# Order of TensorE's queue in a scan stage: side products ahead of the sums over states

**Profile.** The page is one execution under the profiler, slowest core; times in us unless marked ns, Lnnn a source line. Parts: engine busy times, 40 slices in busy tenths (PEclk is TensorE's granted clock), DMA queues, the critical chain, the costliest instruction groups (busy, mean ns, idle before and its releaser), DMA issues. The chain is left out here.

```text
span 2349.2 us, 36183 instructions
## 1 busy us (share of the span) xinstructions
PE 1894.8 (81%) x14410; PEld 1244.4 (53%) x14410; DVE 1314.4 (56%) x1742; ACT 1025.2 (44%) x1787; POOL 732.2 (31%) x464
## 2 busy tenths in 40 slices
PE   2798698788689688889888986788888886887877
PEld 1476466467367266667666762444443441545445
DVE  4643643643554587998989952655555542434434
ACT  5455555455445455464555532344444433222122
POOL 0155055056056165676556750211100000000000
PEclk9999699699699698998999996989989777665676
DMA  5000000000000100000000000000000000000000
GB/s 204 5 1 6 5 1 6 5 1 1 9 2 1 54 1 1 1 1 1 1 1 1 1 28 1 2 2 2 2 1 2 1 2 0 1 5 4 0 4 4
DMA packets 4827, 21.65 MB, mean 9 GB/s; under 512 B 656, under 2 KB 1808, under 8 KB 3216
## 3 DMA queue, kind: packets, MB, share of 16 engines
q1 hardware_dynamic: 4688, 19.63, 2.3%
HBM read 18.58 MB, written 1.05 MB: 8 GB/s over the span
## 5 line engine op out<-in xcount | busy, mean ns | idle before, releaser
L1468 POOL TENSOR_TENSOR mb_hc<-mb_st,mb_cr 128x1024 f32<-128x1024 f32 x128 | 315.5, 2472 | 211.3 <-DVE mb_st L1558 209.3
L1558 DVE TENSOR_TENSOR_SCAN mb_st<-mb_da,psum 128x1024 f32<-128x1024 f32 x128 | 290.3, 2279 | 44.6 <-PE psum L1247 26.6
L1271 PEld LDWEIGHTS psum<-mb_hc,pack_const 128*128 128x128 f32 x2048 | 268.0, 205 | 7.8 <-issue 4.3
L1271 PE MATMUL psum<-mb_hc,pack_const 128*128 128x128 f32 x2048 | 268.6, 288 | 0.0
L1130 POOL TENSOR_TENSOR ffn_hl<-ffn_h,ffn_hh 128x512 fp32r<-128x512 f32 x128 | 164.8, 1289 | 139.7 <-ACT ffn_hh L1034 139.5
L1247 PE MATMUL psum<-mb_dg,mb_dut 64*128 64x256 f32 x1024 | 153.6, 420 | 54.6 <-DVE mb_st L1558 51.0
L913 POOL TENSOR_TENSOR moe_hl<-moe_h,moe_hh 128x512 fp32r<-128x512 f32 x64 | 82.6, 1316 | 338.3 <-ACT moe_hh L902 338.3
L1075 DVE SCALAR_TENSOR_TENSOR ffn_h<-psum,pack_ffn,ffn_s 128x512 f32<-128x512 f32 x128 | 95.7, 751 | 156.0 <-ACT ffn_s L1044 151.2
L1384 ACT ACTIVATE mb_da<-mb_dt,decay 128x512 f32<-128x512 f32 x256 | 169.3, 711 | 0.1
L1247 PEld LDWEIGHTS psum<-mb_dg,mb_dut 64*128 64x128 f32 x1024 | 95.5, 196 | 104.8 <-issue 81.5
L1330 ACT ACTIVATE mb_cr<-psum 128x512 f32<-128x512 f32 x128 | 75.8, 592 | 147.8 <-PE psum L1256 147.4
(11 more groups left out here) (370 smaller groups left out, 4046.6 us busy)
## 6 DMA issues: line engine op xcount, KB each, us to landing
landed<-pack_experts_dram SPq DMA_DIRECT2D x8, 1024.0 KB, 8.1
pack_cross<-pack_cross_dram SPq DMA_DIRECT2D x1, 3086.0 KB, 10.3
pack_setup<-pack_setup_dram SPq DMA_DIRECT2D x1, 1313.0 KB, 6.7
Xin<-xT_dram SPq DMA_DIRECT2D x5, 256.0 KB, 3.0
pack_last<-pack_last_dram SPq DMA_DIRECT2D x1, 1088.5 KB, 5.5
out_dram<-tokens SPq DMA_DIRECT2D x4, 256.0 KB, 2.2
pack_mamba<-pack_mamba_dram SPq DMA_DIRECT2D x1, 894.0 KB, 8.6
pack_const<-pack_const_dram SPq DMA_DIRECT2D x1, 631.5 KB, 3.9
```

Of the source, the lines that this page charges most:

```text
L1271: ins = matmul(k.ps[6 + t][:, p * PAIR:(p + 1) * PAIR], w["ident"], parts[:, :, t, n, :], start=False, stop=i >= 2 * SLOTS - GN and n == G ...
L1468: nc.gpsimd.tensor_tensor(four(hC[:, u % STR, :]), four(st[:, u % STR, :]), by, ALU.mult).then_inc(read, 1)
L1558: nc.vector.tensor_tensor_scan(st[:, u % STR, :][:, way], a[:, way], x[:, way], 0.0, ALU.mult, ALU.add).then_inc(ran, 1)
```

**Old kernel.**

| what | value |
|---|---|
| time, median of 3 runs | 2350.57 us (2349.83 to 2357.49) |
| time of the profiled execution | 2351.39 us |
| its span in the profile | 2349.2 us |
| first and last start of a scan | 807.4 us, 1384.5 us |
| TensorE products busy, whole span | 1894.8 us (81%) |
| VectorE busy, whole span | 1314.4 us (56%) |
| scans on VectorE | 128 of 2279 ns, 290.3 us |
| products by C on GpSimd | 128 of 2472 ns, 315.5 us |
| sums over states on TensorE | 2048 products, 268.6 us |
| between 870 and 1400 us, by windows from 880 to 1400: VectorE busy | 441.2 of 520 us |

**Reference program.**

```python
def _selective_scan(u, dt, A, Bm, Cm, Dp, z):
    def step(h, inp):
        dt_l, u_l, B_l, C_l = inp
        h = jnp.exp(dt_l[..., None] * A) * h + (dt_l * u_l)[..., None] * B_l[:, None, :]
        return (h, jnp.einsum('bdn,bn->bd', h, C_l))
    ...
    y = jnp.moveaxis(ys, 0, -1) + Dp[None, :, None] * u
    return y * jax.nn.silu(z)

def _mamba_dir(xz, conv_w, conv_b, x_proj_w, dt_proj_w, dt_proj_b, A_log, Dp):
    x, z = jnp.split(xz, 2, axis=1)
    x = jax.nn.silu(_causal_conv(x, conv_w, conv_b))
    x_dbl = jnp.einsum('bdl,ed->bel', x, x_proj_w)
    ...
    dtv = jax.nn.softplus(jnp.einsum('brl,dr->bdl', dtv, dt_proj_w) + dt_proj_b[None, :, None])
    return _selective_scan(x, dtv, -jnp.exp(A_log), Bm, Cm, Dp, z)
```

**Patch.** The call of `add(u - 2)` in TensorE's loop moves from behind the replication to the end of the loop's body, behind the side products of the same step. Nothing else is changed; the instructions, their operands and their waits are the same.

```diff
                 if 0 <= u + GN < UNITS:
                     replicate(u + GN)
-                if 0 <= u - 2 < UNITS:
-                    add(u - 2)
                 if q < PH:
                     if s == 3:
                         project(q)
...
                     if c + 1 < NCH and s >= 12:
                         enter(("x0", "x1", "z0", "z1")[s - 12], c + 1)
+                if 0 <= u - 2 < UNITS:
+                    add(u - 2)
```

**After the run.** Faster: a run takes 0.69% less time than it did.

The changed kernel takes 2336.14 us (median of 6 runs, 2331.82 to 2345.10) against 2352.94 us before (6 runs, 2348.76 to 2357.49): ratio 0.9931, 95% interval 0.9907 to 0.9955. It is faster by 0.7%.

A forecast was written before the change was run, and what follows sets the result against it. VectorE was taken to pace much of a scan-stage phase, TensorE the steps entering the next chunk. 2350.6 us less 14 (projection) and 3 (second rate), plus 3 (late operands), gave 2337 us, range 2323 to 2347 us.

The forecast's parts named there:

- The copy of the projection: Scan stage, step 3: the projection goes ahead of the sums, its copy comes about 2 us sooner in seven phases, 14 us.
- Where the sums had run slowly: Step 3 after TensorE idled, sums taking 3.62 us: the projection would run slowly instead, so still 2 us counted.
- VectorE has a scan and the splitting to do behind the copy: VectorE after the projection's copy: a scan already fed and the splitting, so later sums should not hold it.
- The second of the two rate products of a phase: VectorE's wait in three phases, 7.0 us in all: sums of 1.95 us leave its front, part returns, 3 us gained.
- The cost of late operands: TensorE's queue: output and turn products, whose operands come late, hold the sums behind them; 3 us taken off.
- GpSimd hardly waits for the sums, so their delay is hidden: GpSimd's waits for sums, 1.0 us in all before: the sums' own delay is hidden.
- The strongest way to the other side: Two rates, two turns a phase block TensorE up to 1.95 us each, feeds come later; near 2359 us; slower given 0.06.

**Why the prediction was right, and which terms were off.**

**The main cause.** VectorE takes its work in order and stood waiting for the copy of the projection, 31.8 us in seven phases, because the sums of an older unit were ahead of the projection in TensorE's queue. With the whole change that wait is 18.1 us. With the projection alone moved ahead the kernel took 2332.95 us (ratio 0.9923, 20.4 us less than before), and the scan stage, from the first scan's start to the last one's end, took 560.0 us instead of 579.4 us, against 557.5 us with the whole change. With every other side product ahead and the projection put back behind the sums the ratio was 0.9991 and the stage 577.7 us. The projection's place is enough for nearly all of the gain, and without it nearly nothing is left.

**The time.** Forecast were 2337 us and a range of 2323 to 2347 us; measured were 2336.14 us, so the forecast of a faster kernel held. But the agreement to 1 us is partly luck. The stage gained 21.9 us, where the terms of the forecast made 14. Against that, the forecast started from 2350.6 us, and the median of six runs is 2352.94 us; the part behind the stage took 2.8 us longer in the profile after (965.2 against 962.4 us); and the remaining 2.3 us are no more than the part ahead of the stage spreads, which the change does not touch: the first scan started between 804.2 and 820.2 us over all the profiles taken, at 807.4 and 814.5 us in two profiles of the same kernel before. What the runs bear out is the direction and the stage's gain.

**Term by term.**
- The copy of the projection, forecast 2 us in each of seven phases, 14 us: measured 31.8 - 18.1 = 13.7 us. The mean is right; the single phases are not. Where the sums had run slowly the forecast counted 2 us as well, because the projection would run slowly in their place. It did (3.08 us for its four products in one such phase), but the wait fell there from 7.54 to 4.19 us, by 3.35 us; where the sums had run fast it fell only from 2.01 to 1.08 us. That VectorE has a scan and the splitting to do behind the copy, so that the later sums do not hold it, was right too: with the projection alone moved, the scans' waits for their feed rose only from 26.6 to 28.2 us.
- The second of the two rate products of a phase, forecast 3 us, what is left of 7 us after 4 us that return: this is the step that was mis-sized. The wait, 8.5 us in four phases, went whole. The reason given for it, the sums that no longer stand ahead of the rate, is enough for the wait but not for a gain: with the rates alone moved ahead all four waits went too, but 4.9 us came back as new waits for the rates in the three other phases and 3.4 us as waits of the scans for their feed, and the stage gained 0.9 us. What the forecast overlooked is that the projection's place does it as well: with the projection alone moved and the rates still behind the sums, the four waits were gone, and only 1.3 us of new waits for the rates and 1.6 us at the feed came in their stead. In the kernel before, TensorE was idle for 2.66 us just before such a rate, the granted clock was 0.50, and the sums took 3.62 us; with the projection ahead it was idle for 0.75 us, the clock was 1.00 and the sums took 1.95 us.
- In three phases the first scan waits for the decays that ScalarE makes for it. This wait stood at nothing in the forecast; it was 7.7 us, and none after the whole change. It goes with the other side products (turns, output, centre, mean, entries), and with them the scans wait more for their feed: 8.1 us more after the whole change, where the forecast had 7 us of losses (4 us that return, 3 us for late operands).
- The cost of late operands, forecast 3 us: the other side products alone made the stage 3.0 us longer, with a ratio of 1.0018. That this is the forecast's 3 us is chance: the parts do not add up. Moved ahead alone, the rates made the stage 0.9 us shorter and the others 3.0 us longer, but both together 1.7 us shorter. In that kernel VectorE waited 7.3 us more than before and was busy 8.8 us less, which no term of the forecast holds.
- "GpSimd hardly waits for the sums, so their delay is hidden" was only partly right. With the whole change GpSimd waits 18.3 us for them instead of 1.0 us. That costs little as long as the scans hardly wait for GpSimd; with the sums a whole unit later GpSimd waited 136.4 us for them and the stage grew to 599.4 us.
- The strongest way to the other side, side products without operands that block TensorE when the sums no longer fill the time, exists: with the rates alone ahead the first rate held TensorE for 2.18 us in one phase, where it had been 0.39 us. But no such part made the stage longer by more than 3.0 us, and a time of 2359 us would have needed 8 us net of all gains.

The Trainium skill, "Perfetto Trace Analysis", section "Optimization Strategy", advises to take the engine to be sped up, find the gaps on it and make what it waits for start sooner. The runs here agree, with one addition: of the gaps on VectorE that the change addresses, shortening the one of 31.8 us closed the one of 8.5 us as well, and moving the small one first (the rates alone) gained 0.9 us.

**What stays open.** The 2.8 us behind the stage: in two profiles of the kernel before that part took 962.4 us each, in all six profiles of kernels with another order 963.3 to 967.5 us. So a part of the gain may be lost there; where was not found. Nor was a kernel tried with the projection and the rates alone ahead, which would show whether the others add anything to it.

**What to carry to other kernels.**

In the in-order queue of an engine, put first the work whose result another engine is waiting for, and behind it the work whose result is wanted only units later; ask for each item who waits for it and for how long. One item that heads a chain can carry the whole gain, so try it alone: here one of eight kinds of side product gave 19.4 of 21.9 us of the stage, and all the others together, without it, 1.7 us. A wait that disappears is not yet a gain: with the rates alone ahead 8.5 us of waits went, and 8.3 us came back elsewhere. Judge such a change by the stage that it touches when the rest of the kernel spreads by more than the gain.

**What the runs showed of the hardware.**

In the kernel before the scan stage repeated almost exactly, and what stands ahead of it did not. Two profiles of the same kernel had stages of 579.4 and 579.3 us, with the same waits, while the first scan started at 807.4 and 814.5 us. From 600 to 700 us, ahead of the stage, the windows show granted clocks that differ in the same stretch of time of two executions of one kernel (before, then the kernel before once more):

```profile
600.00:700.00 100.00, 77.77 (x505) 52.49 (x506) 55.78 (x104) 48.82 (x100) 27.26 (x22) 0.78 0.01 3
```

```profile
600.00:700.00 100.00, 78.90 (x486) 50.12 (x485) 57.12 (x106) 48.92 (x100) 22.27 (x18) 0.74 0.01 3
```

The later execution had done 486 products in this window where the earlier had done 505. That the clock makes the spread was not shown.

The same VectorE instruction took one of two times. In the kernel before, the fourteen products of `dt` and `u` in the stage (128x512, L1535) took 2.7 us each; with every side product but the projection ahead, six of them took 0.69 us and eight 2.7 us. GpSimd was at work for at least 2.1 us beside each of the long ones and for at most 0.64 us beside each of the short ones. That GpSimd makes the difference was not tested.
